# A fused recurrence, linear-recurrent and quantised feed-forward kernel: block 0 of the first feed-forward in split precision, with the start and the vector work rearranged

### Which function is being tuned?

```python
def rglru_layer(x):          # gated recurrence
    x1 = gelu(x @ Wp1.T + bp1)
    x2 = relu((x @ Wp2.T + bp2) @ conv_w.T + conv_b)
    r, i = sigmoid(x2 @ Wa.T + ba), sigmoid(x2 @ Wx.T + bx)
    a = exp(-8 * softplus(-Lam) * r)
    y = scan(h = a * h + sqrt(1 - a * a) * i * x2)
    return (x1 * y) @ Wp3.T + bp3

def ffn(h):                  # six 4-bit linears with LoRA, three blocks
    for blk in range(3):
        y = gelu(layernorm(qlora(h, 2 * blk)) * gamma[blk] + beta[blk])
        h = qlora(y, 2 * blk + 1) + h
    return h

def lru(u):                  # one step of a complex linear recurrence
    return 2 * (re(x_new) @ C_re.T - im(x_new) @ C_im.T) + u @ D.T   # x_new from lambda, the state and gamma * (u @ B.T)

x = x + rglru_layer(layernorm(x))
x = x + ffn(layernorm(x))
x = x + lru(layernorm(x))
x = x + ffn(layernorm(x))
```

### What does the change do?

- The small vectors are no longer a DMA of their own but the last columns of the DMA that brings the two weights for the convolution; one wait covers both. The transposes of the first LayerNorm pair are put ahead of the weight folding on TensorE, VectorE does its statistics first, ScalarE copies the transposed pair (VectorE did), and the 20 warm-up matmuls become 15.
- ScalarE scales B (two times four activations); VectorE did.
- On TensorE the second half of the first `fold_lru` goes behind the last LoRA products.
- Block 0 of the first feed-forward uses the same high and low parts as all other blocks. The parts of weights 0 and 1 are made ahead of it, and once; centring weight 0 is put into the making of its parts.
- Around LN3 and LN4 the making of those parts is gone, the high part of the recurrence's row is copied by ScalarE, the transposes of LN3's second pair alternate with the `lru` matmuls, and in the last block of the first feed-forward tile 1 of x is updated ahead of the low parts of the second pair's activations.

```diff
-CENTRED_LATE = (2, 4)
+CENTRED_LATE = (0, 2, 4)
 CHAIN = (5, 0, 6, 0, 0, 0)
-WARM_UP = 20
+WARM_UP = 15
...
+        FOLDVEC = sb("FOLDVEC", [P, 2 * KC * D + VW])
+        WFOLD = FOLDVEC[:, 0:2 * KC * D].rearrange("p (a k d) -> p a k d", a=2, k=KC)
+        vec = FOLDVEC[:, 2 * KC * D:]
...
             pair(0)
-            sy.dma_start(vec[:], vec_d).then_inc(ld["vec"], 16)
-            sy.dma_start(WFOLD[:], wfold_d).then_inc(ld["fold"], 16)
+            sy.dma_start(FOLDVEC[:], fold_vec_d).then_inc(ld["fold"], 16)
             pair(1)
...
             ff_weight(0)
+            ff_weight(1)
             sy.wait_ge(rows_zero, 1)
             sy.dma_start(rows[0:NROW - 1], rows_d).then_inc(ld["rows"], 16)
             sy.dma_start(rows[LOW_ROW:LOW_ROW + NROW - 1], rows_d).then_inc(ld["rows"], 16)
             sy.dma_start(CT[:], c_d).then_inc(ld["c"], 16)
-            for i in range(1, NLIN):
+            for i in range(2, NLIN):
                 ff_weight(i)
             sy.dma_start(WD[:], dd_d).then_inc(ld["d"], 16)
...
-                if (use, b, j) == (0, 0, 0):
-                    pe.wait_ge(wf_done, 1)
-                elif j == 0 and (use == 0 or b == 0):
+                if use == 0 and j == 0:
                     pe.wait_ge(wf_hi, parts_of_weight(2 * b))
                     pe.wait_ge(wf_lo, parts_of_weight(2 * b))
                 if (use, b, j) == (0, 0, 1):
                     between()
                 for i in range(TPP):
                     ffa_row(use, b, j, i)
-                if (use, b) == (0, 0):
-                    for i in range(TPP):
-                        for k in range(KC):
-                            pe.wait_ge(n_hi, ln + KC * j + k + 1)
-                            ins = pe.matmul(out[i], H[j][:, k, i * P:(i + 1) * P], WF[0][:, k, :], start=False, stop=(k == KC - 1))
-                        ins.then_inc(a_mm, 1)
-                    return
-
...
             def ffb(use, b, j):
 
                 f = ffn(use, b)
-                if (use, b) == (0, 0):
-                    if j == 0:
-                        pe.wait_ge(wf_done, 2)
-                    for m in range(KC):
-                        for k in range(KC):
-                            pe.wait_ge(g_done, KC * (NPAIR * f + j) + k + 1)
-                            ins = pe.matmul(h_bank(j, m), WF[1][:, k, m * P:(m + 1) * P], G[j][:, k, :],
-                                            start=False, stop=(k == KC - 1), skip_group_check=True)
-                        ins.then_inc(b_mm, 1)
-                    return
-                if j == 0 and (use == 0 or b == 0):
+                if use == 0 and j == 0:
                     pe.wait_ge(wf_hi, parts_of_weight(2 * b + 1))
                     pe.wait_ge(wf_lo, parts_of_weight(2 * b + 1))
...
                 pe.matmul(T[:, 0, 0:P], SQ[:, 0, 0:P], SQ[:, 0, 0:P], start=True, stop=True)
+            pe.wait_ge(consts, 1)
+            turn_norm(LN1, 0)
             fold_conv(0)
             fold_conv(1)
-            pe.wait_ge(consts, 1)
-            turn_norm(LN1, 0)
             fold_conv_bias()
             project2(0)
             turn_norm(LN1, 1)
...
             project1(1)
             lora(range(NLO))
             fold_lru(0, 0)
-            fold_lru(0, 1)
             project3(0)
             lora(range(NLO, NLIN))
+            fold_lru(0, 1)
             project3(1)
             turn_norm(LN2, 0)
             fold_lru(1, 0)
...
             turn_norm(LN3, 0, (1,))
...
+            def scale_b(n):
+                act.wait_ge(ld["b"], 16)
+                act.wait_ge(bfac_ready, 1)
+                for k in range(SC):
+                    ins = act.activation(BN[:, n, k], BN[:, n, k], ACT.Identity, scale=bfac[:, n, k:k + 1])
+                ins.then_inc(b_scaled, 1)
...
+            def lru_row_high():
+                act.wait_ge(lrow_mm, 1)
+                act.wait_ge(id_zero, 3)
+                act.activation(lrow[0:2 * LOW_ROW], B[1][0:2 * LOW_ROW, 0:D], ACT.Identity).then_inc(lrow_high, 1)
...
+            norm_copy(LN1, 0)
             act.wait_ge(fold_mm, KC)
             act.activation(WC[:], flat3(B[0]), ACT.Identity).then_inc(conv_copied, 1)
+            conv_out(0)
             norm_copy(LN1, 1)
-            conv_out(0)
             conv_out(1)
             act.wait_ge(logs_done, 1)
             act.activation(small[:, M_LMOD], logs[:, Z_NU], ACT.Exp, scale=-1.0).then_inc(lmod, 1)
             gate_tanh_a(0)
+            scale_b(0)
             gate_tanh_x(0)
             decay(0)
+            scale_b(1)
             gate_tanh_a(1)
             gate_tanh_x(1)
             decay(1)
...
                 gelu_branch(j)
             for i in COPIED[:2]:
                 lora_copy(i)
+            weight_high(0)
             ln_squares(LN2, 0)
             for i in COPIED[2:]:
                 lora_copy(i)
+            weight_high(1)
             for c in range(KC):
                 h_start_high(LN2, 0, c)
             ln_squares(LN2, 1)
...
-                            if use == 0 and NPAIR * b + j < NLIN - 2:
-                                weight_high(NPAIR * b + j + 2)
+                            if use == 0 and (b, j) in ((0, 1), (1, 0), (2, 0)):
+                                weight_high(3 + b)
...
             ffn_layers(0)
             ln_squares(LN3, 0, (1,))
             norm_copy(LN3, 0, (0,))
-            ln_squares(LN3, 1)
+            ln_squares(LN3, 1, (0,))
+            lru_row_high()
+            ln_squares(LN3, 1, (1,))
             norm_copy(LN3, 0, (1,))
-            weight_high(0)
+            norm_copy(LN3, 1, (0,))
             ln_squares(LN4, 0, (0,))
-            norm_copy(LN3, 1)
+            norm_copy(LN3, 1, (1,))
             ln_squares(LN4, 0, (1,))
-            weight_high(1)
             for c in range(KC):
                 h_start_high(LN4, 0, c)
             ln_squares(LN4, 1)
...
-            def h_start_low(j):
+            def h_start_low(use, j):
 
                 for c in range(KC):
-                    if j:
+                    if (use, j) == (1, 1):
                         dve.wait_ge(n_hi_last, c + 1)
                     else:
-                        dve.wait_ge(n_hi, NT * LN4 + c + 1)
+                        dve.wait_ge(n_hi, NT * (LN2, LN4)[use] + KC * j + c + 1)
                     low(HL[j][:, c], h_bank(j, c), HH[j][:, c], n_lo)
 
...
             def gelu_parts(use, b, j):
 
-                if (use, b) == (0, 0):
-                    return
                 n = gn(use, b, j)
                 for c in range(KC):
                     dve.wait_ge(g_done, KC * (NPAIR * ffn(use, b) + j) + c + 1)
                     high(GH[j][:, c], G[j][:, c], g_hi)
                     if (use, b, j, c) == (0, NBLK - 1, 1, 0):
                         ln_norms(LN3, 0, (0,))
+                if (use, b, j) == (0, NBLK - 1, 1):
+                    residual(use, 1)
                 dve.wait_ge(g_hi, KC * n + 1)
...
             dve.memset(root_eps[:], math.sqrt(EPS))
-            dve.wait_ge(ld["vec"], 16)
+            ln_stats(LN1, 0)
+            ln_norms(LN1, 0)
+            dve.wait_ge(ld["fold"], 16)
             dve.tensor_scalar(gam[:], vec[:, V_GAM * KC:(V_GAM + NBLK) * KC].rearrange("p (v c) -> p v c", c=KC),
                               math.sqrt(D), None, ALU.mult).then_inc(gam_ready, 1)
             link(dve.tensor_scalar(hb[:], vec[:, V_BA * KC:(V_BX + 1) * KC].rearrange("p (v c) -> p v c", c=KC), 0.5, None,
                                    ALU.mult))
             dve.tensor_tensor(b13[:], vec[:, V_B1 * KC:(V_B1 + 1) * KC], vec[:, V_B3 * KC:(V_B3 + 1) * KC], ALU.add).then_inc(bias_sum, 1)
-            for _ in range(7):
+            beside(exp_chain, 4)
+            ln_stats(LN1, 1)
+            for _ in range(3):
                 beside(exp_chain, 1)
                 beside(decay_chain, 1)
-            ln_stats(LN1, 0)
-            beside(exp_chain, 2)
-            ln_norms(LN1, 0)
-            ln_stats(LN1, 1)
-            beside(exp_chain, 2)
-            for t in tiles(0):
-                dve.wait_ge(ln_turn, t + 1)
-                dve.tensor_copy(H[0][:, :, t * P:(t + 1) * P], norm_bank(LN1, t)).then_inc(n_hi, 1)
             ln_norms(LN1, 1)
             dve.wait_ge(bconv_mm, 1)
             dve.tensor_tensor(bconv[:], XB[:, 0, 0:KC], vec[:, V_CONVB * KC:(V_CONVB + 1) * KC], ALU.add).then_inc(bconv_done, 1)
-            for _ in range(NS):
+            for _ in range(7):
                 beside(exp_chain, 1)
                 beside(decay_chain, 1)
             dve.wait_ge(bconv_done, 1)
             conv_out(0)
+            for _ in range(NS):
+                beside(exp_chain, 1)
+                beside(decay_chain, 1)
             conv_out(1)
-            scale_b(0)
-            scale_b(1)
-            scale_weight(0)
             gated(0)
             decay_squared(0)
+            scale_weight(0)
+            scale_weight(1)
             dve.wait_ge(consts, 1)
```

(100 more changed lines are left out.)

### What did one profiled run look like?

The page is one execution under the profiler, slowest core; times in us unless marked ns, Lnnn a source line. Parts: engine busy times, 40 slices in busy tenths (PEclk is TensorE's granted clock), DMA queues, the critical chain, the costliest instruction groups (busy, mean ns, idle before and its releaser), DMA issues.

```text
span 111.2 us, 1983 instructions; the slowest of 8 cores (110.1 to 111.2 us)
## 1 busy us (share of the span) xinstructions
PE 103.5 (93%) x634; PEld 89.1 (80%) x634; DVE 79.3 (71%) x279; ACT 66.6 (60%) x175; POOL 44.3 (40%) x113
## 2 busy tenths in 40 slices
PE   6999869999999999999999999997988999999890
PEld 6999658888688667888978987966867999999790
DVE  0198925896982689797679896886886778878261
ACT  4102032879960634888988878376477778788700
POOL 6514177778884303512305404143343431441200
PEclk9999999988888899999999999999999999999999
DMA  1989999999400000000000000000000000000112
GB/s 29 179 329 318 291 283 356 286 339 340 151 0 0 0 0 0 9 0 0 3 0 0 0 6 0 0 0 0 0 0 6 0 0 0 0 3 6 47 47 94
DMA packets 3998, 8.68 MB, mean 78 GB/s; under 512 B 586, under 2 KB 1108, under 8 KB 3732
## 3 DMA queue, kind: packets, MB, share of 16 engines
q1 hardware_dynamic: 3988, 8.56, 24.7%
HBM read 8.03 MB, written 0.52 MB: 77 GB/s over the span
## 4 chain that ended last, share of the span: by engine, by line
PE 63%; DVE 14%; ACT 10%; POOL 4%; DMA 4%; issue 2%; POOLq 0%; SPq 0%; DVEq 0%
PE XA L614 7%; PE T L543 6%; PE A L347 5%; PE BB L568 5%; PE A L359 4%; PE BB L572 4%; DMA vec<-vectors 4%; PE T L347 3%; POOL rstd L911 3%; PE A L463 3%; ACT NRM L721 3%; DVE X L1274 2%; DVE NRM L1048 2%; ACT SQ L791 2%; PE A L354 2%; PE XA L347 2%
## 5 line engine op out<-in xcount | busy, mean ns | idle before, releaser
L917 POOL TENSOR_TENSOR rstd<-ss,mhalf 128x1 f32<-128x1 f32 x24 | 14.9, 632 | 30.5 <-ACT SQ L791 30.5
L911 POOL TENSOR_TENSOR rstd<-ve,mhalf 128x1 f32<-128x1 f32 x16 | 9.2, 586 | 21.3 <-ACT NRM L721 16.1
L814 ACT ACTIVATE G<-T,vec,gam 128x256 f32<-128x256 f32 x24 | 12.2, 562 | 4.2 <-PE T L543 4.2
L721 ACT ACTIVATE NRM<-X,sbias 128x256 f32<-128x256 f32 x12 | 6.1, 508 | 8.7 <-DVE sbias L1030 8.5
L543 PE MATMUL T<-ident,NRM 128*128 128x128 f32 x48 | 9.4, 295 | 1.0 <-ACT NRM L799 0.7
L1017 DVE CAST GH<-G 128x256 fp32r<-128x256 f32 x20 | 5.9, 293 | 5.1 <-ACT G L814 4.8
L543 PEld LDWEIGHTS T<-ident,NRM 128*128 128x128 f32 x48 | 5.0, 141 | 4.4 <-ACT NRM L799 3.8
L614 PE MATMUL XA<-CT,BN 128*128 128x256 f32 x32 | 8.3, 411 | 0.0
L642 PE MATMUL T<-SQ 128*128 128x128 f32 x40 | 7.1, 360 | 1.0 <-DVE SQ L1318 1.0
L642 PEld LDWEIGHTS T<-SQ 128*128 128x128 f32 x40 | 6.9, 272 | 1.0 <-DVE SQ L1318 1.0
L568 PE MATMUL BB<-GH,W 128*128 128x256 f32 x48 | 7.7, 282 | 0.0
(11 more groups left out here) (261 smaller groups left out, 293.2 us busy)
## 6 DMA issues: line engine op xcount, KB each, us to landing
QI<-q SPq DMA_DIRECT2D x6, 256.0 KB, 14.1
WF<-scales SPq DMA_DIRECT2D x6, 256.0 KB, 14.1
BN<-lru_b SPq DMA_DIRECT2D x1, 1024.0 KB, 11.3
CT<-lru_c SPq DMA_DIRECT2D x1, 1024.0 KB, 13.2
X<-x SPq DMA_DIRECT2D x2, 256.0 KB, 5.4
WFOLD<-w_fold SPq DMA_DIRECT2D x1, 512.0 KB, 6.3
WGATE<-w_gates SPq DMA_DIRECT2D x1, 512.0 KB, 7.6
WP<-w_p SPq DMA_DIRECT2D x2, 256.0 KB, 7.9
```

Of the source, the lines that this page charges most:

```text
L721: act.activation(NRM[:, t], X[:, t], ACT.Square, scale=1.0 / math.sqrt(D), bias=sbias[:, t:t + 1], accum_out=ve[:, t:t + 1]).then_inc(ln_v ...
L814: act.activation(G[j][:, c], T[:, c, 0:PT], ACT.Gelu, scale=gam[:, b, c:c + 1], bias=col(V_BET + b, c)).then_inc(g_done, 1)
L911: pool.tensor_tensor(rstd[:, t:t + 1], ve[:, t:t + 1], mhalf[:], ALU.pow).then_inc(ln_rstd, 1)
L917: pool.tensor_tensor(rstd[:, t:t + 1], ss[:, t:t + 1], mhalf[:], ALU.pow).then_inc(ff_rstd, 1)
```

### What were the times without the change?

| | before |
|---|---|
| median time of 3 runs | 111.76 us (111.65 to 112.35) |
| time of the profiled execution | 113.23 us |
| its span on the slowest core (5) | 111.2 us |
| spans of the 8 cores | 110.1 to 111.2 us |
| TensorE matmul busy | 103.5 us, 93% |
| VectorE busy | 79.3 us, 71% |
| ScalarE busy | 66.6 us, 60% |
| GpSimd busy | 44.3 us, 40% |
| chain that ended last | PE 63%, DVE 14%, ACT 10%, POOL 4%, DMA 4% |

### What was predicted before the run?

TensorE's own work was taken to set the time up to about 65 us, then a VectorE, ScalarE and GpSimd chain to 82 us. Sum: 111.8 - 0.9 + 0.7 - 0.9 - 0.9 = 109.8 us, range 108.0 to 111.7.

### Faster or slower?

Run time went up by 4.3%.

The changed kernel took 116.96 us (median of 4 runs, 116.43 to 119.64), against 111.89 us before on the same chip: ratio 1.043, with a 95% interval of 1.032 to 1.055. It is slower by 4.3%, where 109.8 us was forecast.

The account below looks back on a forecast made before the run.

Parts of the forecast that it names:

- An earlier gate, minus 0.9 us: At the start: the first projection's output is taken before the second pair is copied, so the 1.0 us wait mostly goes.
- The recurrence, plus 0.7 us: In the recurrence: ScalarE's scaling of B makes the Gelu and third projection later against TensorE's work, costing 0.7 us.
- Block 0 in parts, minus 0.9 us: First feed-forward: four passes at 1.44 instead of 1.73 us save 1.16 us; small waits from splitting activations leave minus 0.9.
- Around LN3 and LN4, minus 0.9 us: Between 65 and 82 us: the chain loses 0.60 us of weight part and 0.67 of low parts; other links take some.
- The way to the other side: Before block 0: late Gelu and late parts of weights 0 and 1 idle TensorE, 112.8 us; slower by over 1%: 0.08.

### Why was the prediction wrong?

**Main cause: weights 4 and 5 are prepared too late in the first feed-forward.** The stretch from the first product of block 0 to the first update of x grew from 25.0 to 29.7 us. With the preparation of weights 3 to 5 and the state's row put back to the old places it fell to 26.2 us, and cores that kept the full clock were level with the kernel before (108.4 to 108.7 us); with that move alone made in the kernel before, the stretch rose to 27.9 us and the kernel was slower by 3.1%. In ScalarE's fixed list the copy of a weight's high part stands ahead of the copy and the norms that TensorE needs, and waits for VectorE to finish the weight. TensorE idles 1.8 and 1.3 us for it. With ScalarE's copies behind the norms and nothing else changed, the stretch fell by 2.5 us, to 27.2 us. What remains is read from the chain and was not tested by itself: ahead of the update of x VectorE makes the low part of weight 5 (0.60 us) and four links of the state's row (1.9 us).

**Second cause: waits of TensorE after which single cores run at half clock.** B scaled by ScalarE delayed the Gelu of the recurrence: counted from the first gate it ended after 17.9 us instead of 16.0 with VectorE scaling B. TensorE idles 1.4 to 2.2 us for it in the eight cores. In some cores the granted clock then falls to 0.50. With only the front of the change made (the new start, B scaled by ScalarE, the moved half of the fold; block 0 as before), two such cores took 31.4 us from gate to block 0 where those at full clock took 28.1, and ended at 113.0 and 113.2 us against 109.1 to 110.7. Eight cores are run and the slowest counts. With this wait at 1.4 to 2.2 us, 10 of 32 cores in four profiled executions fell to half clock behind it; with the scaling back on VectorE and the wait at 0.8 us, none of 16 in two. With the weights back in place, scaling B on VectorE again took the ratio from 1.029 to 1.006. With the weights late the kernel still took 115.1 us (ratio 1.042), and three cores had the low clock behind the wait of 1.8 us for a norm. What the scaling alone is worth there is open: the changed kernel was timed only in the first set of runs (111.89 us before, 116.96 us after), and the single edits in later runs, where the kernel before took 110.42 and 110.52 us. By the Trainium skill ("TensorE: Matmul & The Clock Gate", section "What's actually happening") the halved clock is the default and activity releases it. The traces agree as far as they go: in the profiled executions nearly all falls to about 0.50 ahead of the last matmul have a wait of 1.7 to 2.2 us of TensorE just ahead (one, in core 3 of the changed kernel at 75 to 78 us, has only shorter ones, 1.3 and 0.7 us, some microseconds earlier), and the profiled kernel before, whose longest wait of TensorE once at work is 1.0 us, has none.

Step by step:

- *An earlier gate, minus 0.9 us, as its wait of 1.0 us goes.* Right in seven cores: the wait fell to 0.3 us, and the first gate began at 12.4 to 14.3 us instead of 14.4 to 15.0. In core 1, the slowest, it began at 16.3 us: its x landed over 2 us later than in core 0, the folding now stands behind the norms of x, TensorE waited 1.7 us for them, and the folding then ran at 0.51 of the clock, 3.18 us instead of under 2. A late core is not new by itself: with the old front too, in the kernel with only the late weights, one core began its gate at 16.26 us, after TensorE had waited 1.4 us for the convolution's weights. The forecast weighed the order of the work in one core, and neither the spread of x's landing over eight cores nor what a gap does to the clock.
- *The recurrence, plus 0.7 us, as the Gelu comes late.* The mechanism was right, the size was not. At full clock, the way from the first gate to block 0 took 25.2 us with the old front and 27.5 us in the changed kernel: plus 2.3 us, of which 2.2 us is TensorE's wait for the Gelu (with only the front of the change made it was 28.1 us, plus 2.9). The forecast read ScalarE as at work without a gap into the Gelu. In fact it stood idle three times between 21.9 and 24.3 us (0.27, 0.21 and 0.57 us), and the 3.4 us of scaling moved the Gelu by 1.9 us. The extra that single cores lose to the clock was not in the sum at all.
- *Block 0 in parts, minus 0.9 us.* This is the step that failed. It priced TensorE's records, 1.44 us instead of 1.73 a pass, and took for granted that TensorE sets the time there up to about 65 us. A pass of six records of 0.71 us and six more did take 1.44 us (40.53 to 41.97 us in core 0). But the stretch got longer, with TensorE waiting for norms that come through squares, norms and copies on ScalarE, GpSimd and VectorE. With the old places of the weights, block 0 in parts costs 1.2 us of the stretch (26.2 against 25.0 us); with the new ones, 4.7 us. The new places of the weights 3 to 5 stood in the diff and got no term in the sum; alone they cost 2.9 us.
- *Around LN3 and LN4, minus 0.9 us, as the making of weight parts leaves the chain.* Right: from the first update of x to the end 42.0 to 42.4 us in most cores instead of 43.1 to 43.5.
- *The way to the other side.* It named VectorE's load and the late Gelu, and gave 112.8 us; a kernel slower by over 1% had a chance of 0.08. It looked for the idle time ahead of block 0, and there was some (the 2.2 us for the Gelu); most of the loss came within the feed-forward, behind weights 4 and 5.

One thing worked the other way. In the first set of runs the kernel before ran 15 to 16 us at 0.81 of the clock; the same front at full clock needed 25.2 us from gate to block 0 instead of 28.0. The changed kernel spent less time in that state (none in cores 0 to 3), so there it could get up to 2.8 us back and was still slower by 4.3%. Whether its gaps are the reason was not tested. What is left when both causes are taken away, ratio 1.006, fits a start that gains over a microsecond, a way to block 0 that loses it again (26.3 to 26.8 us against 25.2), plus 1.2 us in block 0 and minus 1.1 us behind it.

Not settled: why one core falls to half clock after a given wait and another does not; what makes block 0 in parts 1.2 us longer with the weights early, though TensorE has less to do there (it waits 1.3 us for norms instead of 0.7, and 0.6 us for an operand from VectorE that it did not wait for before); and what the changed kernel's ratio would be on the chips of the later runs.

### What carries over to other kernels?

A matmul's saving can be lost where work moves onto the engines that feed TensorE: read who makes its operands before pricing it, and give every moved instruction of a fixed order a term of its own, asking what stands behind it when its input is late. In a kernel whose time is that of the slowest of eight cores, a wait of TensorE can cost more than its length: here some cores paid 1.5 to 3.3 us more behind a wait of 1.7 to 2.2 us.

### What did the runs show of the hardware?

- The low clock has two forms here. In the first set of runs 0.81 held for 15 to 16 us in all eight cores of the kernel before. In the later runs the same code up to block 0 ran at 1.00 in all eight cores of a profiled execution. By the Trainium skill ("TensorE: Matmul & The Clock Gate", section "Seeing it yourself") a limiter takes a die to 13/16 of the clock once three of its cores run dense matmuls; the traces of the first set agree in the figure (0.81), the profiled ones of the later runs do not show it. The other form, 0.50, came in single cores after waits.
- GpSimd's pair of rstd operations took 1.06 us in one place of the changed kernel (core 1) and 2.18 us in another, where VectorE ran the three passes on weights shown under it, and the second norm of the pair waited 0.5 us for it:

```profile
45.59 1.06 POOL L914 TENSOR_TENSOR rstd<-ss,mhalf 128x1 f32<-128x1 f32 x2 [0.98 <-ACT SQ L782]
...
50.15 2.18 POOL L914 TENSOR_TENSOR rstd<-ss,mhalf 128x1 f32<-128x1 f32 x2 [3.50 <-ACT SQ L782]
...
50.45 0.88 DVE L1188 SCALAR_TENSOR_TENSOR W<-WF,wsum,W 128x256 fp32r<-128x256 f32 x2
...
51.24 0.69 DVE L1153 SCALAR_TENSOR_TENSOR WF<-QI,WF 128x512 f32<-128x512 int32 x1
```

By the Trainium skill ("SBUF — State Buffer", section "SBUF: two separate sides") GpSimd and VectorE share a pair of ports, which a VectorE operation with two inputs in SBUF holds for its whole length against a GpSimd operation that reads it. The rows agree; no run here took the VectorE passes away from under it.
